# The transposed one-hots of the attention pass, compared with a column of partition numbers in a PSUM bank

### What does this kernel compute?

```python
e = a_src[src] + a_dst[dst]                      # [edges, 4]
e = jnp.where(e > 0, e, 0.2 * e)
alpha = _segment_softmax(e, dst, N)              # softmax over the edges of one destination
msgs = alpha[:, :, None] * x_proj[src]           # [edges, 4, 32]
agg = jax.ops.segment_sum(msgs, dst, num_segments=N)
```

### What was edited?

One column of PSUM bank 0 is filled once, before the pass, with the partition numbers. In each of the 416 batches the comparison that writes `ghotT` becomes a `tensor_tensor` of the places (bf16, SBUF) with that f32 column, broadcast along the row, where it was a `tensor_scalar` with a column of SBUF as its scalar. The engine, the size of the output and the waits are as before.

```diff
         bank_p = PS[:, 0, P:2 * P].rearrange("p (t h) -> p t h", h=H)
         bank_iota = PS[:, 0, 0:P]
+        bank_place = PS[:, 0, 2 * P:2 * P + 1]
...
             link(v.tensor_copy(bank_iota, iota[:]))
+            link(v.tensor_copy(bank_place, sidx[:, 0, 0:1]))
...
-                v.tensor_scalar(ghotT[:, q % 2].rearrange("p j e -> p (j e)"),
+                v.tensor_tensor(ghotT[:, q % 2].rearrange("p j e -> p (j e)"),
                                 gplaces[:, b, (q % 2) * BATCH:(q % 2 + 1) * BATCH, :].rearrange("p j e -> p (j e)"),
-                                sidx[:, 0, 0:1], None, ALU.is_equal).then_inc(s_ghotT, 1)
+                                bank_place.to_broadcast([P, BATCH * P]), ALU.is_equal).then_inc(s_ghotT, 1)
```

### Where does the old version spend its time?

How to read it: one execution, slowest core, us unless ns; L and a number is a source line. 1 busy time by engine, 2 the same in 40 slices (tenths; PEclk the granted TensorE clock), 3 DMA queues, 4 the chain that set the end, 5 groups by cost and what they waited for, 6 DMA issues and landing times.

```text
span 5747.6 us, 131299 instructions
## 1 busy us (share of the span) xinstructions
PE 4323.5 (75%) x30266; PEld 3605.1 (63%) x30267; DVE 3291.0 (57%) x10211; ACT 2345.6 (41%) x6652; POOL 3346.6 (58%) x3402
## 2 busy tenths in 40 slices
PE   3578878878778888629999996777777777777763
PEld 2466666666666666518888995566566566665652
DVE  6778888888888888872222344443443444444446
ACT  2344444444444444202220014555555555555543
POOL 4677777777777777300000007777777777777730
PEclk9555555555555555569999997888888888888886
DMA  4344444444444344302226654444444444444420
GB/s 116 89 99 96 99 96 98 99 96 98 98 96 99 95 99 99 89 18 84 84 74 213 196 160 108 107 104 105 105 104 107 104 104 107 104 106 105 104 50 23
DMA packets 532711, 579.76 MB, mean 101 GB/s; under 512 B 314446, under 2 KB 402934, under 8 KB 532455
## 3 DMA queue, kind: packets, MB, share of 16 engines
q1 hardware_dynamic: 423945, 351.49, 21.9%
q0 software_dynamic: 108512, 225.86, 17.2%
HBM read 522.03 MB, written 54.92 MB: 100 GB/s over the span
## 4 chain that ended last, share of the span: by engine, by line
POOL 31%; PE 31%; issue 18%; DVE 10%; DMA 3%; DVEq 3%; ACT 2%; POOLq 1%; SPq 0%; ACTq 0%
POOL work L794 27%; PE PS L1011 12%; PE PS L992 8%; POOL work L774 4%; PE PS L946 4%; DMA work<-tab_proj,idx 2%; DVE ACC L1674 2%; DVE region L1615 1%; PE PS L977 1%; PE PS L1164 1%; DVEq L839 1%; POOL work L739 1%; PE PS L959 1%; PE PS L1065 1%; ACT X L1236 0%
## 5 line engine op out<-in xcount | busy, mean ns | idle before, releaser
L794 POOL DMA_INDIRECT work<-tab_ps,idx x1664 | 1577.3, 948 | 1585.1 <-DMA tab_ps<-region 1078.1
L774 POOL DMA_INDIRECT work<-tab_proj,idx x1664 | 1704.5, 1024 | 525.7 <-issue 489.4
L992 PE MATMUL PS<-work,X 128*128 128x138 f32 x3328 | 1003.3, 456 | 265.9 <-DVE ACC L1674 260.3
L992 PEld LDWEIGHTS PS<-work,X 128*128 128x128 f32 x3328 | 797.8, 323 | 452.1 <-DVE ACC L1674 230.2
L1134 PE MATMUL PS<-work,region 128*128 128x128 f32 x3328 | 590.5, 332 | 421.5 <-DVE ACC L2009 348.5
L1998 DVE TENSOR_TENSOR PS<-work,PS 128x512 f32<-128x512 f32 x416 | 289.0, 695 | 973.6 <-DMA work<-tab_ps,idx 939.2
L1134 PEld LDWEIGHTS PS<-work,region 128*128 128x128 f32 x3328 | 510.7, 234 | 461.9 <-DVE ACC L2009 440.9
L946 PE MATMUL PS<-region 128*128 128x98 bf16 x3328 | 742.8, 358 | 3.1
L1011 PE MATMUL PS<-region,work 128*128 128x384 bf16 (+1 forms) x4802 | 561.3, 279 | 132.6 <-DVEq L1862 129.1
L1332 ACT ACTIVATE work<-PS 128x512 f32<-128x512 f32 x416 | 248.4, 597 | 967.7 <-DVE PS L1998 962.5
L2009 DVE TENSOR_TENSOR ACC<-ACC,PS 128x128 f32 x1664 | 470.0, 282 | 263.9 <-DVE ACC L2009 107.3
(11 more groups left out here) (365 smaller groups left out, 5328.3 us busy)
## 6 DMA issues: line engine op xcount, KB each, us to landing
work<-adj SPq DMA_DIRECT2D x147, 784.0 KB, 4.2
X<-place_rows SPq DMA_DIRECT2D x208, 256.0 KB
work<-place_rows SPq DMA_DIRECT2D x208, 256.0 KB
work<-in_edge_attr SPq DMA_DIRECT2D x1664, 32.0 KB
adj<-X SPq DMA_DIRECT2D x416, 98.0 KB, 1.7
work<-tab_proj,idx POOLq DMA_INDIRECT x1664, 2.5
work<-tab_ps,idx POOLq DMA_INDIRECT x1664
X<-masks SPq DMA_DIRECT2D x52, 96.5 KB
```

Of the source, the lines that this page charges most:

```text
L774: nc.gpsimd.indirect_dma_start(out=rows_in[:, k, 0:XW], out_offset=None, in_=tab_proj, in_offset=bass.IndirectOffsetOnAxis(ap=idx[:, k % U ...
L794: nc.gpsimd.indirect_dma_start(out=edge_got[:, q, PLACE[j], :], out_offset=None, in_=tab_ps, in_offset=bass.IndirectOffsetOnAxis(ap=idx[:, ...
L992: mm = nc.tensor.matmul(message_bank(j), D[:, k % 8, :], rows_in[:, k, :], start=True, stop=True)
```

### How long did it take before?

| | before |
|---|---|
| median of 3 runs | 5750.98 us (5749.8 to 5753.75) |
| the profiled execution, its own time | 5749.51 us |
| its span in the trace | 5747.6 us |
| busy share: PE, DVE, ACT, POOL | 75%, 57%, 41%, 58% |
| in 900 to 1300 us, inside the attention pass: PE, DVE, ACT, POOL busy | 321.87, 328.80, 175.16, 308.05 of 400 us |

### What was predicted before the run?

GpSimd was taken to bound the attention pass; its 70 us gain was cut to 1.5 to 2 us a turn, some 45 us, because DVE ends nearly as tight, giving 5706 us, range 5660 to 5757 us.

### Did it help?

About level: a run takes 0.22% more time than it did.

The changed kernel takes 5763.47 us (median of 18 runs, 5759.8 to 5765.96), the kernel before in the same job 5751.06 us (median of 18 runs, 5745.05 to 5754.82). The ratio is 1.0022, with a 95% interval of 1.0015 to 1.003: the change makes the kernel slower by 12.4 us, 0.2%. The span in the trace grew from 5747.6 to 5758.4 us.

A forecast was written before the change was run, and what follows sets the result against it.

The forecast's parts named there:

- GpSimd has hardly any time to spare: Attention pass: 872 gathers fill 1200 us, each 0.94 us or more of work behind 0.30 us of fixed issue.
- The old comparison keeps GpSimd from memory and the PSUM form leaves it alone; 0.17 us a batch, 70 us: Gathers beside the comparison: 1.19 us with the old form, 0.95 us with PSUM; 416 batches give GpSimd back about 70 us.
- It costs DVE 141 us: The comparison on DVE: 679 ns in place of 340 ns over 416 batches, or 5.4 us in each of 26 turns.
- Once a turn DVE stands still for 4.4 us until gathered rows land, and that can absorb the cost: DVE's stop once a turn, 65.5 us in 15 waits, read as waiting for gathered rows and able to absorb added work.
- Together the waits give some 7 to 8 us a turn: DVE's stop plus its TensorE waits, against 5.4 us of cost and about 2.7 us of faster gathers a turn.
- its other part: DVE's waits for TensorE in each chain of maxima, up to 1.8 us, partly filled by the longer comparison.
- The strongest way to the other side: DVE's waits hold and it bounds the pass; only 4.4 of 5.4 us absorbed, about 5777 us; chance of slower 0.14.

### Why was the prediction wrong: DVE had less time to give than was counted?

**The measured outcome and its main cause.** Moving the comparison's second operand into PSUM made the kernel slower by 12 us (5751.06 to 5763.47 us, ratio 1.0022). GpSimd's gathers did get faster, from 1.024 to 0.997 us each, 46 us over the 1,664 of the attention pass. But the comparison takes 678 ns of DVE in place of 343 ns, and with it DVE, and TensorE that waits for its additions, could no longer keep the ring of gathered rows ahead: GpSimd's idle time per gather rose from 0.305 to 0.340 us, 58 us in all, in waits for slots and indices. That it is DVE's time was shown by adding to DVE's work and by taking from it. With 0.33 us of another comparison taken out of each batch of four gathers (part of the plain one-hot left out), GpSimd's idle time was 0.305 us with the old comparison and with the new one, and the kernels took 5763.04 and 5711.31 us. With a copy of 338 ns added to each batch the gathers took 1.018 us in both kernels, the idle time was 0.307 us with the old comparison and 0.339 us with the new one, and they took 5743.42 and 5793.26 us. That the new comparison's read of PSUM hinders another engine is not needed to explain the loss: with it in place and DVE's loop written out, the idle time was back at 0.305 us.

**"GpSimd has hardly any time to spare": right.** In the kernel before, 1,280 gathers kept it busy or in its fixed 0.30 us for all but a trace of 1,700 us, and taking work off DVE did not make that kernel faster (5763.04 us).

**"The old comparison keeps GpSimd from memory and the PSUM form leaves it alone; 0.17 us a batch, 70 us": right in kind, but it explains 6 of the 46 us measured.** The prediction read the 1.19 us of a gather that ran beside the old comparison as its work. The rows around that gather, from the timeline of the kernel before, have another DVE instruction that was running when the gather began, a window one-hot (both inputs bf16 in SBUF):

```profile
1304.00 0.56 DVE L1615 TENSOR_TENSOR region<-region 128x784 bf16<-128x784 bf16 x1
1304.19 1.19 POOL L774 DMA_INDIRECT work<-tab_proj,idx  x1 [0.30 <-issue]
1304.48 0.29 DVE L1674 TENSOR_TENSOR ACC<-ACC,PS 128x138 f32 x1
1304.68 0.34 DVE L1623 TENSOR_SCALAR X<-X,sidx 128x512 bf16<-128x512 bf16 x1
```

In the kernel after, the same place with the new comparison (L1625) has the same 1.19 us:

```profile
1309.48 0.55 DVE L1617 TENSOR_TENSOR region<-region 128x784 bf16<-128x784 bf16 x1
1309.65 1.19 POOL L774 DMA_INDIRECT work<-tab_proj,idx  x1 [0.30 <-issue]
1309.95 0.28 DVE L1676 TENSOR_TENSOR ACC<-ACC,PS 128x138 f32 x1
1310.16 0.67 DVE L1625 TENSOR_TENSOR X<-X,PS 128x512 bf16<-128x512 bf16 x1
```

A count over the timelines from 500 to 2100 us, by the DVE instruction that runs 0.1 us after a gather has begun, bears this out. The last two columns are the time above the usual 0.94 us, extended to 1,664 gathers:

| running on DVE | before: gathers | after: gathers | before: us in all | after: us in all |
|---|---|---|---|---|
| the comparison, old form | 46 | none | 6 | 0 |
| a window one-hot | 294 | 262 | 101 | 81 |
| another instruction without a PSUM operand | 283 | 132 | 29 | 8 |
| one with a PSUM operand, or none | 581 | 803 | 0 | 0 |

So the old comparison delayed one gather in 26, by 0.09 us each. When it started 0.8 us into a gather that met nothing else it cost nothing: 34 such gathers took 0.94 to 0.95 us. The other 40 us came because the order in time shifted and fewer gathers met the other instructions. That was not foreseen, and it can go the other way: with the copy added, the changed kernel's gathers were back at 1.018 us. That the gain came within 24 us of the 70 us counted is luck. The Trainium skill describes such a pair of ports ("SBUF — State Buffer", "SBUF: two separate sides"): DVE, in a two-port mode or, against a GpSimd instruction that reads SBUF, with two SBUF inputs, and GpSimd exclude one another, and the one that starts first holds the ports for its whole instruction. The trace agrees in that a gather waits for the rest of the DVE instruction: with 0.35 us of a window one-hot left the gather took 0.24 us longer, with 0.65 us left 0.51 us. Which port it is no run here shows.

**"It costs DVE 141 us": right.** DVE's busy time rose by 143 us.

**"Once a turn DVE stands still for 4.4 us until gathered rows land, and that can absorb the cost": the step that failed.** A turn is one pass through DVE's loop, 16 batches, and the stop is the turn of that loop. It stayed after the change (3.6 to 4.0 us), when the gathered scores had been ready for 2.8 us before DVE moved. With the first 13 turns written out in a row it was absent, and a turn took 82.7 us against 85.1 us in the half that kept the loop. Before the change a wait for gathers ran at the same time: in 900 to 2100 us ScalarE's copy of the gathered scores waited 58.6 us for a gather's DMA, in 26 waits, and after the change not at all; and with the old comparison and the turns written out, DVE waited for the gathered scores instead, 4.4 us in the mean. Only what stuck out of the loop turn was slack: from 4.6 to 3.8 us, 0.8 us a turn in place of 4.4. With the copy added as well the stop shrank to 3.0 to 3.4 us, so part of the 3.8 us may still have been a wait. The Trainium skill has a rule for such a stop ("Runtime: NRT & Kernel Launch", "Instruction fetch mechanics"): a taken branch to code that isn't held makes the engine wait for its fetch. That the stop goes with the branch the trace agrees; that it is a fetch no run here shows.

**"Together the waits give some 7 to 8 us a turn": the sum was too high, its other part too low.** Between 500 and 1200 us DVE's waits fell from 15.5 to 10.4 us a turn, 5.1 us. Most of that, 4.6 us, came from its waits for TensorE, for which about 3 us had been allowed. Against it stand 5.5 us more of work. The difference, 0.4 to 0.5 us in each of 26 turns, is the 12 us of the result. To keep the gain in the gathers as well, the waits would have had to give up another 1.8 us.

**The strongest way to the other side, named as "the waits do not give way, DVE becomes what bounds the pass", with 5777 us,** is what happened, in kind. Its loss of 26 us is near the 12 us only because two errors stand against each other: it let the stop give 4.4 us a turn, where it gave 0.8, and the short waits nothing, where they gave 4.6. The chance of 0.14 that was given to it rested on the same 4.4 us.

**What stays open.** After the change neither engine alone sets the pass: with 3.6 us more on DVE a turn grew by 1.3 us only, since waits between DVE, TensorE and GpSimd gave way again. How these hand-offs share the rest was not taken apart, nor why the order of gathers and DVE instructions shifted as it did.

### What carries over to other kernels?

Before a stop of an engine is counted as slack, see whether what it is said to wait for was really late: a stop without a named releaser that comes once a turn, at the first instruction of the loop, can be the turn itself, and then it absorbs nothing. Before a slow transfer is put down to an instruction that runs beside it, see which instruction was running when it began, and look for a transfer that meets the suspect alone. Where two engines run within a few per cent of each other, freeing one at the price of the other pays only if the other has room; here the same edit was worth -52, -21, +12 or +50 us, depending on what else DVE did. In this kernel moving the operand into PSUM paid only together with a cut of DVE's work or of its loop turns.

### What did the runs show that was not expected?

- Work taken away made the kernel slower: with 0.33 us less of DVE in each batch, and the old comparison, it took 5763.04 us (ratio 1.0024), and with a copy of 338 ns added 5743.42 us (ratio 0.9987). Both kept GpSimd's idle time (0.305 and 0.307 us per gather); the mean gather went to 1.031 and 1.018 us from 1.024 us. Where gathers begin against DVE's instructions is worth some 10 us either way here, and it made 40 of the 46 us that the change gained in the gathers.
- An added DVE instruction cost less than its duration: 338 ns of copy raised DVE's busy time by 0.21 to 0.24 us a batch, while 335 ns more in one instruction raised it by 0.34 us.
- The turn of DVE's loop, which holds 16 batches, stops it for 3.0 to 4.3 us, by the kernel. Writing out 13 turns was worth 47 us to the changed kernel, where the stop is exposed, and 13 to 16 us to the kernel before, where it was hidden and the gain lay in the gathers.
